# A new opening for a 32-batch attention and expert kernel: loads, first value rows, first body and row sends reordered

## The chip, the cores and the metric

One core of a Trainium2 chip (trn2) runs the whole program. The metric is the device time of one execution in microseconds; lower is better. TensorE is called PE here, VectorE DVE, ScalarE ACT, GpSimd POOL, and SP is the engine whose queue issues most DMAs.

## The reference

The input x is 32 batches of 256 tokens with 128 features, all float32. It is normalised over the features (xn), and two branches are added to it.

```python
xn = _layernorm(x)
x = x + attn(xn) + ffn(xn)

# attn, 8 heads of 128
q, k, v = xn @ Wq.T, xn @ Wk.T, xn @ Wv.T
g = -softplus(xn @ Wg.T + bg); G = cumsum(g)          # gates, along the 256 tokens
lam = softplus(xn @ Wdl.T + Lparam)                   # a weight per head and dyadic level of t - s
A = (q k / sqrt(128)) * exp(G_t - G_s) * lam[level(t - s)]   # for s <= t
out = layernorm((A @ v) @ Wo.T + xn) * ln_g + ln_b

# ffn, 8 experts, each token goes to one of them
logits = rms(xn) @ gate_w.T
out = silu(rms(xn) @ W1[e] + b1[e]) @ W2[e] + b2[e], e = argmax; times the largest softmax score
```

## The kernel before, in words

The program is written by hand, engine by engine; each engine runs its list in order and waits on semaphores. The weights are folded first: `mn_products` forms 8 products M of Wq and Wk and 8 products N of Wv and Wo on PE, from `wstage`, in four groups of four heads; ACT takes the high part of each (`weights_high`), DVE the rest (`weights_low`), so that float32 products run as three passes.

**One body a batch.** `body(b)` of each engine handles batch b: PE forms for three units (pairs of key and query halves) the `arguments` of the exponential (`arg`, from `val` and `level`), the `scores` (`sc`), the value products (`r_u`, into a bank of `misc`), and the weighted sum (`weigh`, `att` by `u` into `acc`); ACT does the exponentials (`exps`), DVE multiplies them with the scores (`products`). The same body already prepares batch b+1 (Z products, the transposed gates GT) and b+2 (the transposed rows T, the logits DL of gates and levels). The rounds that use the three banks of `misc` have a fixed order.

**Value rows.** For each batch the level weights and the gates have to be laid across partitions. ACT writes their high part (`value_high`), DVE the rest (`parts`) into `p2`, POOL splits the gates in three (`gate_parts` into `pg`), and SP sends all three to HBM and reads them back into `val` (`value_rows`). PE's first `arguments` of a body wait for that (`vrows`).

**The router.** The expert logits of all 8192 rows come from x transposed in HBM (`xT`, four pieces of 1 MB): `columns(c)` loads a piece, `router(c)` multiplies it, `turn_logits(c)` transposes the result. Two of the pieces lie in `wstage`, so they can only be loaded when the weight products are done.

**Rows and sort.** x comes in parts (`X_TILES`). DVE takes the statistics of 4 tiles of rows a body (`row_stats`), ACT and POOL normalise them. DVE's `sort()` is a generator: at three places of a body it does one piece of the expert sort. When the slots are known, POOL sends each normalised row to its slot in HBM (`send_rows`, an indirect DMA for each tile of 128 rows). `zero_rows` first fills that array with zeros, in four DMAs of SP. After body 15 the experts run, then bodies 16 to 31 add their results.

SP's list of bodies is serial: `value_rows(b+1)`, then zeros or expert weights, then the store of batch b-1, a wait for its landing, and the load of the residual of batch b+1:

```python
value_rows(b + 1)
if weights:
    expert_weights(b - 4)
elif isinstance(b, int) and b < SENT0:
    zero_rows(b)
store(b - 1, i - (1 - k), 1 - k, stored_half)
load_base(b + 1, 1 - k, loaded_half)
```

Of the kernel before, what the change touches and what calls it, by code (L numbers as in the profile page):

```python
# [21 lines left out]
ALU = mybir.AluOpType  # L22
# [36 lines left out]
BESIDE = ["U0", "U1", "GT", "U2", "U3", "T", "Z0", "Z1", "DL", "Z2", "Z3"]  # L59
BANKS = 3  # L60
# [51 lines left out]
def build(nc, a, out):  # L112
    ctx = ExitStack()
    with ctx:
# [64 lines left out]
        rowst = sb("rowst", [P, SENDS, XW])  # L179
        slotst = sb("slotst", [P, SENDS], U32)  # L180
# [72 lines left out]
        def rounds_of(b):  # L253

            if b is None:
                return PREPARE
            if isinstance(b, int) and b == NB - 1:
# [58 lines left out]
        w_in = sem("w_in")  # L316
        gate_in = sem("gate_in")
        wlog_in = sem("wlog_in")
        w2_in = sem("w2_in")
        wstage_in = sem("wstage_in")  # L320
# [83 lines left out]
        x_in = [sem(f"x_in{c}") for c in range(4)]  # L404
# [19 lines left out]
        W_IN = 7 * 16  # L424
# [3 lines left out]
        def _(sp):  # L428
# [13 lines left out]
            for dst, name in ((ident[:], "c_ident"), (gate[:, 0:E], "gate"), (rmsw[:], "rmsw")):  # L442
                sp.dma_start(dst, a[name]).then_inc(gate_in, 16)
            for dst, name in ((wlog, "wlog"), (zbias, "zbias")):
                sp.dma_start(dst[:], a[name]).then_inc(wlog_in, 16)
            columns(0)
            sp.dma_start(wstage[:], a["w4"].rearrange("k p d -> p k d")).then_inc(wstage_in, 16)
            columns(1)
# [3 lines left out]
            def zero_rows(b):  # L452

                sp.dma_start(rows_tiles[:, b * RT // SENT0:(b + 1) * RT // SENT0, :],
                             rowst[:, 0:1, :].broadcast_to([P, RT // SENT0, XW])).then_inc(zeroed, 16)
# [60 lines left out]
            sp.wait_ge(mn_full, 4)  # L516
            tiles(1)
            columns(2)
            columns(3)
            tiles(2)  # L520
            for dst, name in ((kP, "c_kP"), (tileid, "c_tile"), (lng, "lng"), (lnb, "lnb")):
                sp.dma_start(flat(dst), a[name]).then_inc(w_in, 16)
            for dst, name in ((before, "c_before"), (allones, "c_all"), (eid, "c_eid")):
                sp.dma_start(flat(dst), a[name].bitcast(BF16)).then_inc(w_in, 16)
# [3 lines left out]
            def body(b, i, k, stored_half, loaded_half, weights=False):  # L528

                if isinstance(b, int) and b == HALF - 1:  # L530
                    first_rows()
                value_rows(b + 1)
                if weights:
                    expert_weights(b - 4)
                elif isinstance(b, int) and b < SENT0:
# [5 lines left out]
            tiles(3)  # L541
            sp.wait_ge(zero_set, 1)
            zero_rows(0)
            body(1, 0, 1, False, False)
            body(2, 1, 0, False, False)
            body(3, 1, 1, False, False)
            for dst, name in ((b1t, "b1t"), (b2row, "b2row")):
# [44 lines left out]
        def _(pe):  # L592
# [6 lines left out]
            def mn_products():  # L599

                pe.wait_ge(wstage_in, 16)
                for k in range(4):
                    src = 2 * (k // 2)
                    for q in range(4):
                        h = 4 * (k % 2) + q
                        dst = (sc[:, k % 2] if k < 2 else arg_bank[k % 2].rearrange("p (h d) -> p h d", d=D))[:, q]
                        mm = nc.tensor.matmul(dst, wstage[:, src, h * D:(h + 1) * D], wstage[:, src + 1, h * D:(h + 1) * D],
                                              start=True, stop=True)
                    mm.then_inc(mn_full, 1)

            def gate_mean():
# [3 lines left out]
                nc.tensor.matmul(misc[:, 0, 0:E], ones128[:], gate[:, 0:E], start=True, stop=True).then_inc(gate_summed, 1)  # L615
# [18 lines left out]
            def ranks():  # L634

                pe.wait_ge(onehot_done, 1)
                pe.wait_ge(exp_done, 6)
# [49 lines left out]
            def arguments(b, k, n, first):  # L687
# [6 lines left out]
                if n == 0 and isinstance(b, int) and b == 2:  # L694
# [20 lines left out]
            def weigh(b, n, first, heads=range(H)):  # L715

                ks, qt = UNITS[n]
                if 0 in heads:
                    if n == 0 and not first:
                        pe.wait_ge(ln_step, 4 * b - 3)  # L720
                    if n == 0 and first:
                        pe.wait_ge(logit_out, 4)
# [11 lines left out]
            def body(b, k, first=False, left=NB, seam=False):  # L734

                c, kn = b + 1, 1 - k
                rest = not (first or seam)
                one, two = left >= 1, left >= 2
                first_heads, last_heads = range(H // 2), range(H // 2, H)
                if rest:  # L740
                    weigh(b - 1, 2, False)
                arguments(b, k, 0, first)
                if not seam:
                    scores(b, k, 0, first, (0,))
                    r_u(b, k, (0,))
                scores(b, k, 0, first, (1,))
# [5 lines left out]
                if first:  # L752
                    router(2)
                arguments(b, k, 1, first)
                r_u(b, k, (2, 3))
                if first:
                    turn_logits(2)
                scores(b, k, 1, first, (0,))
                scores(b, k, 1, first, (1,))
                arguments(b, k, 2, first)  # L760
                if first:
                    router(3)
                else:
                    weigh(b, 0, first, first_heads)
                scores(b, k, 2, first)
                if first:
                    turn_logits(3)
                if two:
                    r_turn(b, "T", b + 2)
                if first:  # L770
                    weigh(b, 0, first, first_heads)
# [4 lines left out]
                weigh(b, 0, first, last_heads)  # L776
                if one:
                    r_z(b, kn, (2, 3))
                if isinstance(b, int) and b == 1:
                    ranks()  # L780
                weigh(b, 1, first, first_heads)
                weigh(b, 1, first, last_heads)
# [42 lines left out]
            router(0)  # L825
            r_turn(None, "T0", 0)
            r_logits(None, "DL0", 0, "T0")
            turn_logits(0)
            mn_products()
            router(1)  # L830
            pe.wait_ge(mn_used, 1)
            r_z(None, 0, (0, 1))
            r_turn(None, "T1", 1)
            pe.wait_ge(mn_used, 2)
            r_z(None, 0, (2, 3))
            r_gt(None, 0)
            turn_logits(1)
            r_logits(None, "DL1", 1, "T1")
            pe.wait_ge(level_in, 32)
            pe.wait_ge(mn_used, 4)  # L840
            body(0, 0, first=True)
            for b in range(1, 4):
                body(b, b % 2)
            with pe.Fori(2, HALF // 2) as i:
# [14 lines left out]
        def _(act):  # L859
            nc.scalar.preload_act_table_set("natural_log_exp_and_others")  # L860
# [28 lines left out]
            def rows(b):  # L889

                if not isinstance(b, int) or 1 <= b <= STATS:
                    deviations(b + 1, FIRST - STEP + STEP * b, STEP)
                if not isinstance(b, int) or 2 <= b <= STATS + 1:
                    rms(b, FIRST - 2 * STEP + STEP * b, STEP)
# [14 lines left out]
            def weights_high():  # L909

                for k in range(4):
                    act.wait_ge(mn_full, k + 1)
                    if k < 2:
                        ins = nc.scalar.activation(m_p[:, 0, 4 * k:4 * k + 4, :], sc[:, k], ACT.Copy, scale=float(D) ** -0.5)
                    else:
                        ins = nc.scalar.copy(n_p[:, 0, 512 * (k - 2):512 * (k - 1)], arg_bank[k - 2])
                    ins.then_inc(mn_high, 1)
# [53 lines left out]
            def body(b, k, first=False, left=NB, early=False):  # L971
                c, kn = b + 1, 1 - k
                one, two = left >= 1, left >= 2
                if one:
                    softlog(None if first else b - 1, "DL1" if first else "DL", c)
                if early and not first:
                    rows(b)
                exps(b, k, 0, first)
# [4 lines left out]
                if not first:  # L983
                    out_rstd(b - 1)
                if not (isinstance(b, int) and b == HALF):
                    u_out(b, 1)
                if first:
                    deviations(1, EARLY, FIRST - EARLY)
                    logitsT_out(2)
                exps(b, k, 1, first)  # L990
                if one:
                    value_high(c)
                if first:
                    rms(0, 0, EARLY)
                    rms(1, EARLY, FIRST - EARLY)
                    normal_rows(EARLY, READY - EARLY)
                u_out(b, 3)
                if first:
                    logits_out(2)
                exps(b, k, 2, first)  # L1000
                if first:
                    logitsT_out(3)
                    logits_out(3)
                    rows(b)
# [8 lines left out]
                if isinstance(b, int) and b == 1:  # L1013
# [29 lines left out]
            logitsT_out(0)  # L1043
            act.wait_ge(wlog_in, 32)
            logits(None, "DL0")
            softlog(None, "DL0", 0)
            loglam(0)
            value_high(0)
            logits_out(0)
            weights_high()  # L1050
            z_out(None, (0, 1))
            logitsT_out(1)
            turn(None, "T1", 1)
            z_out(None, (2, 3))
            logits_out(1)
            logits(None, "DL1")
            body(0, 0, first=True, early=True)
            body(1, 1, early=True)
            with act.Fori(1, STATS // 2) as i:
# [612 lines left out]
```

## Time and profile before

| | |
|---|---|
| median of 3 runs | 761.68 us (759.67 to 763.84) |
| the profiled execution | 762.86 us, its span 760.7 us |
| PE busy | 729.6 us, 96% |
| DVE, ACT, POOL busy | 559.6, 546.8, 497.0 us |
| mean granted PE clock | 0.993 of full |

The span runs from the first to the last instruction; the 2.2 us between it and the time of the same execution lie outside. PE is the busiest engine by far. Busy shares are means over the whole program; what a change in the opening is worth is read from the stretches there.

### The profile page before, as it was taken

To read this page: it belongs to the slowest core of one execution; us is meant where nothing else is said; L and a number is where in the kernel's file an instruction comes from. 1 tells how busy PE (TensorE), PEld (TensorE's weight loads), DVE (VectorE), ACT (ScalarE), POOL (GpSimd) and SP (SyncE) were. 2 spreads that over 40 slices of the span, in tenths; PEclk is the share of its full clock that TensorE was granted. 3 is DMA by queue.
4 is the path that set the end of the run, shared out by engine and by line. 5 is a ranking of instruction groups with operands and counts; after the bars stand their busy time and mean duration, and the time that the engine had idled before them with its cause. 6 is when DMAs were issued, how large, how long until landed. Compare 5 with 4: busy or idle time off the path is not lost.

```text
span 760.7 us, 23528 instructions
## 1 busy us (share of the span) xinstructions
PE 729.6 (96%) x6923; PEld 667.0 (88%) x6923; DVE 559.6 (74%) x1312; ACT 546.8 (72%) x1639; POOL 497.0 (65%) x902
## 2 busy tenths in 40 slices
PE   5698999999999999999999999999999999999996
PEld 3477889898888999899999999899999999999985
DVE  5659898888888887875555554877777777878766
ACT  4587788888888887765666666777777777777663
POOL 1213447777777877447777775567777777776675
PEclk9899999999999999999999999999999999999999
DMA  6767436444444433332222221233333333333332
GB/s 255 247 168 189 108 88 177 127 124 123 112 111 111 116 85 86 89 92 72 72 70 70 70 73 44 71 91 96 91 96 103 101 94 99 95 96 103 83 102 66
DMA packets 105175, 81.12 MB, mean 107 GB/s; under 512 B 10024, under 2 KB 95261, under 8 KB 104611
## 3 DMA queue, kind: packets, MB, share of 16 engines
q1 hardware_dynamic: 101027, 71.97, 34.6%
q0 software_dynamic: 4096, 8.53, 4.2%
q8 instruction: 23, 0.38, 0.2%
q14 instruction: 29, 0.24, 0.1%
HBM read 45.67 MB, written 34.80 MB: 106 GB/s over the span
## 4 chain that ended last, share of the span: by engine, by line
PE 76%; DVE 9%; DMA 8%; ACT 3%; issue 3%; SPq 1%; DVEq 0%; ACTq 0%
PE acc L729 17%; PE arg L795 8%; PE misc L595 7%; PE misc L597 6%; PE misc L596 6%; PE arg L701 6%; PE sc L595 5%; PE sc L596 4%; PE sc L597 4%; PE acc L811 4%; PE misc L811 4%; DMA values_by_level<-p 4%; DMA val<-gates_by_part 4%; ACT expo L956 2%; DVE att L1192 2%
## 5 line engine op out<-in xcount | busy, mean ns | idle before, releaser
L956 ACT ACTIVATE expo<-arg,negG 128x128 f32<-128x128 f32 x768 | 209.0, 385 | 51.0 <-PE arg L701 48.1
L729 PE MATMUL acc<-u,att 128*128 128x128 f32 x1536 | 190.4, 277 | 0.1
L729 PEld LDWEIGHTS acc<-u,att 128*128 128x128 f32 x1536 | 180.2, 192 | 0.6 <-ACT logit L907 0.4
L1192 DVE TENSOR_TENSOR att<-sc,expo 128x512 f32<-128x512 f32 x192 | 123.2, 683 | 13.2 <-ACT expo L956 9.3
L1028 ACT ACTIVATE att<-arg,b1t 128x128 f32<-128x128 f32 x284 | 81.1, 369 | 56.5 <-PE arg L795 56.5
L866 ACT CAST z_p<-misc 128x512 fp32r<-128x512 f32 x128 | 75.2, 587 | 52.1 <-PE misc L597 44.8
L1145 DVE TENSOR_TENSOR z_p<-misc,z_p 128x512 fp32r<-128x512 f32 x128 | 85.2, 684 | 19.1 <-ACT z_p L866 18.7
L1473 POOL TENSOR_TENSOR idle<-idle 1x1 f32<-1x1 f32 x192 | 38.0, 198 | 86.6 <-ACT rstd L874 42.1
L595 PE MATMUL sc<-z_p,xT_p 128*128 128x512 f32 x192 | 81.2, 423 | 0.1
L701 PEld LDWEIGHTS arg<-val,level 117*128 117x128 f16 x2144 | 65.8, 96 | 14.4 <-issue 12.7
L595 PE MATMUL misc<-xT_p,m_p 128*128 128x256 f32 x256 | 77.3, 302 | 0.7 <-DVE z_p L1145 0.6
L1509 POOL DMA_INDIRECT rows_by_slot<-rowst,slotst x64 | 64.2, 1003 | 17.9 <-issue 17.6
L795 PE MATMUL arg<-att,w1cur 128*128 128x128 f32 x568 | 75.5, 276 | 0.1
L596 PE MATMUL sc<-z_p,xT_p 128*128 128x512 f32 x192 | 75.4, 393 | 0.0
L597 PE MATMUL sc<-z_p,xT_p 128*128 128x512 f32 x192 | 75.1, 391 | 0.0
L1521 POOL DMA_INDIRECT got<-y_by_slot,slotst x60 | 62.2, 1036 | 18.8 <-issue 18.5
L701 PE MATMUL arg<-val,level 117*128 117x48 f16 (+2 forms) x2144 | 71.1, 186 | 2.2 <-DMA val<-gates_by_part 1.7
L596 PE MATMUL misc<-xT_p,m_p 128*128 128x256 f32 x256 | 71.8, 281 | 0.0
L597 PE MATMUL misc<-xT_p,m_p 128*128 128x256 f32 x256 | 71.6, 280 | 0.0
L795 PEld LDWEIGHTS arg<-att,w1cur 128*128 128x128 f32 x568 | 69.0, 192 | 0.9 <-issue 0.5
L1482 POOL TENSOR_TENSOR pg<-gsum,consts 8x256 f16<-8x256 f32 x31 | 19.0, 611 | 61.7 <-DVE gsum L1170 56.9
L595 PE MATMUL misc<-n_p,xT_p 128*128 128x512 f32 x128 | 53.8, 420 | 2.2 <-DVE u L1157 2.2
(170 smaller groups left out, 1659.9 us busy)
## 6 DMA issues: line engine op xcount, KB each, us to landing
values_by_level<-p SPq DMA_DIRECT2D x64, 217.7 KB
val<-values_by_level SPq DMA_DIRECT2D x64, 217.7 KB
rows_by_slot<-rowst SPq DMA_DIRECT2D x4, 1188.0 KB, 7.2
xs<-rows_by_slot SPq DMA_DIRECT2D x71, 66.0 KB, 1.9
y_by_slot<-got SPq DMA_DIRECT2D x71, 64.0 KB, 1.5
out<-base SPq DMA_DIRECT2D x32, 128.0 KB, 1.9
w<-in_xT SPq DMA_DIRECT2D x2, 1024.0 KB, 8.3
wstage<-in_w SPq DMA_DIRECT2D x1, 2048.0 KB, 9.6
```

The source lines that it names most:

```text
L595: nc.tensor.matmul(dst, lhs(0), rhs(0), start=True, stop=False)
L596: nc.tensor.matmul(dst, lhs(0), rhs(1), start=False, stop=False)
L597: return nc.tensor.matmul(dst, lhs(1), rhs(0), start=False, stop=True)
L701: mm = nc.tensor.matmul(arg[:, half, :, t - at:end - at], level[:, x:x + P], val[:, :, t:end], start=(t == at), stop=True, skip_group_chec ...
L729: mm = nc.tensor.matmul(acc[:, qt, :], att[:, n, h, :], u[:, ks, h * D:(h + 1) * D], start=(h == 0 and n < 2), stop=(h == H - 1 and n != 1))
L795: mm = nc.tensor.matmul(arg_bank[q % 2][:, t * P:(t + 1) * P], w1cur[:, q % 2, t * P:(t + 1) * P], xfT[:, q % 2, :], start=True, stop=True)
L866: nc.scalar.copy(dst, src).then_inc(high_done, 1)
L956: ins = nc.scalar.activation(expo[:, m, h, :].rearrange("p (a c) -> p a c", a=2), arg[:, :, h, :], ACT.Exp, bias=negG[:, k, ks, h:h + 1])
L1028: ins = nc.scalar.activation(hT[:, q % 2, t * P:(t + 1) * P], arg_bank[q % 2][:, t * P:(t + 1) * P], ACT.Silu, bias=b1t[:, bass.ds(e, 1), t])
L1145: nc.vector.tensor_tensor(dst, src, as_f32(hi), ALU.subtract).then_inc(misc_used, 1)
L1192: nc.vector.tensor_tensor(att[:, n, 4 * half:4 * half + 4, :], sc[:, half], expo[:, m, 4 * half:4 * half + 4, :], ALU.mult).then_inc(mult_ ...
L1509: nc.gpsimd.indirect_dma_start(out=rows_dram, out_offset=bass.IndirectOffsetOnAxis(ap=slotst[:, q:q + 1], axis=0), in_=rowst[:, q, :], in_ ...
```

## The change

**Loads.** `wstage` comes in two halves, each with its own semaphore, ahead of the first piece of `xT`; `gate`, `rmsw` and `zbias` are issued by ACT. The second piece of `xT` follows the first value rows, the third the second value rows, and the fourth stands behind all of SP's body 1. x comes in six parts of 4, 4, 12, 12, 16 and 16 tiles instead of four of 4, 12, 12 and 36. The zeros of `p2` are written by POOL instead of DVE.

**First work.** PE turns the first rows ahead of `router(0)`, forms the weight products in pieces between other work, and does the scores of unit 0 and two value products ahead of the first `arguments`. The gates of batch 0 are split by POOL instead of DVE. Body 0 has its own text on each engine. Routers 2 and 3 move from body 0 to bodies 1 and 2.

**Sort and sends.** The sort starts four steps later and in smaller pieces, through bodies 2 to 5. Rows are sent in bodies 6 to 13, eight tiles a body, straight from `xn_all`, instead of bodies 4 to 14, six a body, from a copy. The bodies of POOL are written out instead of looped.

```diff
 FIRST, STEP, EARLY = 16, 4, 4
...
-SENDS, SENT0 = 6, 4
+SENDS, SENT0, ZEROS = 8, 6, 4
+TURNED = 4
-X_TILES = ((0, EARLY), (EARLY, FIRST), (FIRST, 28), (28, NT))
+X_TILES = ((0, EARLY), (EARLY, READY), (READY, 20), (20, 32), (32, 48), (48, NT))
...
+            def first_body():
+
+                scores(0, 0, 0, True, (0,))
+                r_u(0, 0, (0,))
+                scores(0, 0, 0, True, (1,))
+                r_u(0, 0, (1,))
+                pe.wait_ge(level_in, 32)
+                arguments(0, 0, 0, True)
+                r_gt(0, 1)
+                r_u(0, 0, (2, 3))
+                arguments(0, 0, 1, True)
+                scores(0, 0, 1, True)
+                router(1)
+                arguments(0, 0, 2, True)
+                turn_logits(1)
+                weigh(0, 0, True, range(H // 2))
+                scores(0, 0, 2, True)
...
+                if quarter:
+                    pe.wait_ge(ln_step, 4 * b - 3)
+                    router(b + 1)
                 arguments(b, k, 1, False)
...
             value_rows(1)
+            sp.wait_ge(mn_full, 4)
+            columns(2)
             tiles(3)
+            for dst, name in ((kP, "c_kP"), (tileid, "c_tile")):
+                sp.dma_start(flat(dst), a[name]).then_inc(w_in, 16)
...
             body(1, 0, 1, False, False)
+            columns(3)
             body(2, 1, 0, False, False)
+            tiles(4)
...
-            assert len(fills) == CONSTS
+            assert len(fills) == CONSTS - 1
...
+            nc.gpsimd.memset(p2[:], 0.0).then_inc(const_set, 1)
...
-                nc.gpsimd.tensor_copy(slotst[:, 0:many], slot[:, bass.ds(SENDS * n, many)]).then_inc(row_copy, 1)
-                nc.gpsimd.tensor_copy(rowst[:, 0:many, :], xn_all[:, bass.ds(SENDS * n, many), :]).then_inc(row_copy, 1)
...
+                for q in range(SENDS):
+                    nc.gpsimd.indirect_dma_start(out=rows_dram, out_offset=bass.IndirectOffsetOnAxis(ap=slot[:, at + q:at + q + 1], axis=0),
+                                                 in_=xn_all[:, at + q, :], in_offset=None).then_inc(row_out[q], 16)
```

**Three places, as the engines' lists have them.** SP from the zeros of its body 1 on, before:

```order
L454 DMA rows_by_slot<-rowst 128x18x132
L481 DMA out<-base 128x128 [waits y_step]
L481 DMA out<-base 128x128
L470 DMA base<-in_x 128x128 [waits base_out0]
L470 DMA base<-in_x 128x128
L494 DMA values_by_level<-p 72x6x258 [waits vhigh_done]
```

and in the changed kernel:

```order
L458 DMA rows_by_slot<-rowst 128x18x132
L485 DMA out<-base 128x128 [waits y_step]
L485 DMA out<-base 128x128
L474 DMA base<-in_x 128x128 [waits base_out0]
L474 DMA base<-in_x 128x128
L441 DMA wstage<-in_xT 128x2048
L498 DMA values_by_level<-p 72x6x258 [waits vhigh_done]
```

The fourth piece of `xT` now stands behind the zeros, the store and the wait for it. PE before the first `arguments` of batch 0, before (DL1, then the arguments; scores and value products come behind):

```order
L597 MATMUL misc<-xT_p,wlog_p 104x256
L701 MATMUL arg<-val,level 128x8x6 [waits vrows,mn_used,level_in]
L701 MATMUL arg<-val,level 128x8x6 x9
L701 MATMUL arg<-val,level 128x8x4
L701 MATMUL arg<-val,level 128x8x2
L701 MATMUL arg<-val,level 128x8x6 x10
L701 MATMUL arg<-val,level 128x8x2
L595 MATMUL sc<-z_p,xT_p 128x512
```

and in the changed kernel:

```order
L639 MATMUL acc<-ident,logitT 128x128 x3
L604 MATMUL sc<-z_p,xT_p 128x512 [waits mn_used]
L605 MATMUL sc<-z_p,xT_p 128x512
L606 MATMUL sc<-z_p,xT_p 128x512
L604 MATMUL misc<-n_p,xT_p 128x512 [waits misc_used]
L605 MATMUL misc<-n_p,xT_p 128x512
L606 MATMUL misc<-n_p,xT_p 128x512
L604 MATMUL sc<-z_p,xT_p 128x512 [waits misc_used]
L605 MATMUL sc<-z_p,xT_p 128x512
L606 MATMUL sc<-z_p,xT_p 128x512
L604 MATMUL misc<-n_p,xT_p 128x512 [waits misc_used]
L709 MATMUL arg<-val,level 128x8x6 [waits vrows,level_in]
```

Twelve products moved ahead of the wait for the value rows. POOL's sends in one body, before:

```order
L1504 COPY slotst<-slot 128x6 [waits zeroed,xn_done,sorted_,gpart_step]
L1505 COPY rowst<-xn_all 128x792
L1473 TENSOR_TENSOR idle<-idle 1x1 [waits row_copy]
L1509 DMA rows_by_slot<-rowst,slotst 9216x132 x6
L1552 TENSOR_TENSOR y<-y,lng 128x256 [waits ln_step,y_done]
```

and in the changed kernel:

```order
L1538 TENSOR_TENSOR pg<-grest,pg 8x256 [waits gpart_step]
L1521 TENSOR_TENSOR idle<-idle 1x1 [waits zeroed,xn_done,sorted_,gpart_step]
L1550 DMA rows_by_slot<-xn_all,slot 9216x132 x8
L1593 TENSOR_TENSOR y<-y,lng 128x256 [waits ln_step,y_done]
L1595 TENSOR_TENSOR y<-y,lnb 128x256 [waits y_step]
```

The two copies are gone, and eight sends stand where six stood.

## Rows read from the trace of the kernel before

**Rows 1.** Busy time by stretch: from:to, length, each engine's busy us; clock, DMA share, GB/s.
```profile
0.00:26.14 26.14, 15.20 (x95) 11.13 (x95) 15.47 (x50) 13.07 (x28) 2.13 (x13) 1.00 0.64 219
26.14:55.16 29.02, 23.78 (x200) 18.68 (x201) 16.27 (x46) 19.53 (x60) 4.93 (x12) 0.88 0.75 222
55.16:76.52 21.36, 18.82 (x181) 16.64 (x178) 19.21 (x45) 16.67 (x50) 9.04 (x17) 1.00 0.78 200
76.52:98.28 21.76, 19.88 (x179) 17.98 (x177) 18.66 (x51) 15.83 (x49) 8.99 (x16) 0.92 0.49 122
...
153.61:244.72 91.11, 89.96 (x882) 81.30 (x880) 75.93 (x186) 78.36 (x232) 72.11 (x117) 1.00 0.42 116
244.72:262.58 17.86, 17.86 (x176) 16.27 (x177) 14.52 (x37) 15.36 (x48) 14.16 (x23) 1.00 0.39 107
```

**Rows 2.** PE's longest wait behind its first instructions: total, times, longest.
```profile
PE acc L624 <- issue: 4.0, 1, 4.0
```

**Rows 3.** The first stretch of low granted clock (the last figures: clock, DMA share, GB/s).
```profile
33.00:39.30 6.30, 5.32 (x36) 3.13 (x37) 2.49 (x5) 3.43 (x12) 0.86 (x5) 0.50 0.84 247
```

**Rows 4.** The chain that ended last, its opening: start, us, what.
```profile
3.76 4.73 DMA w<-in_xT
...
10.56 0.63 PE misc L654 x2
...
19.00 3.49 DMA values_by_level<-p
...
28.61 0.23 PE sc L596
...
43.05 1.06 PE acc L624 x8
...
45.72 0.46 PE acc L631 x4
```

**Rows 5.** DVE's list in time: start, us, line, operation.
```profile
2.41 1.35 DVE L1085 MEMSET p<- 72x1548 uint32 x1 [0.27 <-issue]
...
6.20 0.86 DVE L1101 BATCH_NORM_STATS2 lnst<-xn_all 128x6 f32<-128x128 f32 x4
...
65.68 1.04 DVE L1177 TENSOR_TENSOR p<-lnlam,p 72x258 f16<-72x258 f32 x1
```

**Rows 6.** POOL's list in time.
```profile
29.02 0.61 POOL L1482 TENSOR_TENSOR pg<-gsum,consts 8x256 f16<-8x256 f32 x1 [17.37 <-DVE gsum L1170]
...
261.23 0.59 POOL L1473 TENSOR_TENSOR idle<-idle 1x1 f32<-1x1 f32 x1 [0.89 <-ACT rstd L874]
...
266.36 0.85 POOL L1505 COPY rowst<-xn_all 128x792 f32<-128x792 f32 x1
...
267.63 1.04 POOL L1509 DMA_INDIRECT rows_by_slot<-rowst,slotst  x1 [0.16 <-issue]
...
274.02 0.96 POOL L1509 DMA_INDIRECT rows_by_slot<-rowst,slotst  x1 [0.30 <-issue]
...
277.38 0.60 POOL L1469 COPY xnb<-xn_all 128x256 f32<-128x256 f32 x1
```

**Rows 7.** SP's DMA issues of body 1.
```profile
71.23 0.43 SPq L454 DMA_DIRECT2D rows_by_slot<-rowst  x1
71.70 4.32 SPq L481 DMA_DIRECT2D out<-base  x2
79.11 0.82 SPq L470 DMA_DIRECT2D base<-in_x  x2
```

**Rows 8.** DMA issues by line: times, KB each, median us to landing.
```profile
wstage<-in_xT SPq DMA_DIRECT2D x2, 1024.0 KB, 10.3
...
xn_all<-in_x SPq DMA_DIRECT2D x1, 256.0 KB, 2.8
```

**Rows 9.** The chain in body 8, value rows written and read back.
```profile
198.84 4.72 DMA values_by_level<-p
...
203.90 4.01 DMA val<-gates_by_part
```

More of the change, by code:

```diff
@@ L614, in gate_mean @@
                 pe.wait_ge(gate_scaled, 1)
-                nc.tensor.matmul(misc[:, 0, 0:E], ones128[:], gate[:, 0:E], start=True, stop=True).then_inc(gate_summed, 1)
+                nc.tensor.matmul(misc[:, 2, 0:E], ones128[:], gate[:, 0:E], start=True, stop=True).then_inc(gate_summed, 1)
             def router(c):
@@ L836, in _ @@
             r_gt(None, 0)
-            turn_logits(1)
             r_logits(None, "DL1", 1, "T1")
-            pe.wait_ge(level_in, 32)
+            turn_logits(0)
             pe.wait_ge(mn_used, 4)
-            body(0, 0, first=True)
-            for b in range(1, 4):
+            first_body()
+            for b in range(1, TURNED + 2):
                 body(b, b % 2)
-            with pe.Fori(2, HALF // 2) as i:
+            with pe.Fori(TURNED // 2 + 1, HALF // 2) as i:
                 body(2 * i, 0)
@@ L1046, in _ @@
             softlog(None, "DL0", 0)
+            weights_high(0)
             loglam(0)
             value_high(0)
-            logits_out(0)
[L1050 to L1059, printed above, removed]
+            weights_high(1)
+            weights_high(2)
+            z_out(None, (0, 1))
+            weights_high(3)
+            turn(None, "T1", 1)
+            logitsT_out(0)
+            z_out(None, (2, 3))
+            logits(None, "DL1")
+            logits_out(0)
+            softlog(None, "DL1", 1)
+            u_out(0, 1)
+            loglam(1)
+            first_body()
+            for b in range(1, TURNED + 2):
+                body(b, b % 2, early=True)
+            with act.Fori(TURNED // 2 + 1, STATS // 2) as i:
                 body(2 * i, 0, early=True)
@@ L1269, in body @@
                 next(sorting, None)
-                if stats and not first:
-                    if isinstance(b, int) and b == 3:
-                        dve.wait_ge(x_in[3], 16)
-                    row_stats(b + 2, FIRST + STEP * b, STEP)
+                if stats:
+                    part = X_PART.get(FIRST + STEP * b) if isinstance(b, int) else None
+                    if part is not None:
+                        dve.wait_ge(x_in[part], 16)
+                    row_stats(b + 3, FIRST + STEP * b, STEP)
                 if two:
@@ L1277, in body @@
                     z_out(b, (0, 1))
[L1278 removed]
+                products(b, k, 2, False)
                 if two:
@@ L1584, in body @@
                 if not first and not (isinstance(b, int) and b == NB - 1):
-                    if not half and not isinstance(b, int):
-                        for q in range(SENDS):
-                            pool.wait_ge(row_out[q], 16 * (b - SENT0))
-                    elif isinstance(b, int) and SENT0 < b <= HALF:
+                    if isinstance(b, int) and SENT0 < b <= HALF:
                         for q in range(SENDS):
```

365 lines of the change are left out of this document (184 added, 181 removed).

## The prediction

> **What bounds the kernel now.** I read the busy time by stretch first. A body late in the first half takes 17.86 us and PE is busy for all of it [rows 1]: PE is the bound, and the change takes no matmul away. So only what stands on top of PE's work can be won. The stretches are cut at the first `arguments` of a body. The opening takes 26.14 us before batch 0 has its arguments, with PE busy for 15.20. Body 0 takes 29.02, body 1 21.36, body 2 21.76, where 17.86 would do plus the router; bodies 3 to 5 take 55.33 (153.61 less 98.28), where three times 17.86 is 53.6; bodies 6 to 10 take 91.11, 1.8 above five such bodies [rows 1].
>
> PE's waits say what is on top in body 0: 4.0 us ahead of `router(2)` [rows 2], whose piece of `xT` is loaded late behind the weights, with 5.24 us of idle time in all (29.02 less 23.78) [rows 1]. Behind that wait the granted clock was at 0.50, the 1.2 GHz level, for 6.3 us of which PE worked 5.3 [rows 3]; at half rate that costs another 2.7. In body 2 the clock's mean was 0.92 [rows 1], again after an idle time.
>
> **The change, part by part.** Times are those of the profiled execution, 762.86 us with a span of 760.7; it is 1.2 above the median of 761.68.
>
> *Start to the first turned rows.* DVE's statistics of the first rows start at 6.20, behind the mean of the gate weights, for which every fill has to be done [rows 5]. From there T0 comes 4.36 later, at 10.56 [rows 4, 5]. Now the statistics come first, the 1.35 us fill of `p2` is gone from DVE [rows 5], and the rows, whose load is the first issued (at about 0.8), need 2.8 us to land [rows 8]. Start 3.6, so T0 at about 7.9: 2.7 earlier. This rests on POOL's fill of `p2`, 3096 elements where DVE had 1548, since ACT and PE wait for all fills before they begin. No row shows a POOL fill. Nearest are its copy, 792 elements in 0.85 us (1.07 ns each, so 3.3 us, done at about 4.2, hidden), and its two-input operation on float16, 256 in 0.61 (2.4 ns, 7.4 us, done at 8.3, which would give back all 2.7) [rows 6]. A fill reads nothing, so I take the copy's rate. The Trainium skill (GPSIMD Engine Reference, Elementwise side-by-side cycle accounting) states about 2.6 cycles an element for a two-input operation; at its 1.2 GHz the fill would take an estimated 6.7 us, and by that the forecast would end 2 us later.
>
> *To the first arguments.* From the end of `parts` (19.00) to the arguments (26.14) are 7.1 us of transfers [rows 1, 4]. `parts` moves up by the 2.7 and by some 0.7 more, as DVE no longer splits the gates first: it ends near 15.6, the value rows land near 23. PE is not there yet. Following its new list with the durations of the old (DL0, 24 weight matmuls, Z, T1, router 0, Z, GT, DL1, each behind its casts on ACT and DVE) I get to the scores at 22.5, and with twelve scores and value products of 0.23 [rows 4], 2.8 us, to the arguments at 25.3. That is 0.8 earlier than 26.14, with 2.8 us of work already done and one router (1.06 and 0.46 [rows 4]) still to come.
>
> *Body 0.* Router 2 and 3 leave it (3.0 us, moved, not saved), router 1 comes in. I walk the list with the same durations and find waits of 0.8 (exponentials of unit 0), 0.4, 0.4 and 0.9 (turned rows, late on DVE behind 12 tiles of statistics): 2.5 in place of 5.2 idle, and body 1, with 2.5 us of idle time in it, kept its clock at 1.00 [rows 1]. Body 0 then takes 19.4, body 1's arguments come at 44.7 instead of 55.16: **-10.5**, of which 3.0 are only postponed.
>
> *Body 1.* 17.86, router 2 and its turning 1.5, and 1.5 of waits (ACT is behind with the row norms of batch 0, which were spread out before): 20.9 against 21.36: **-0.5**.
>
> *Body 2, the new wait.* `router(3)` needs the fourth piece of `xT`, and this load now stands on SP behind the zeros, the store of batch 0, the wait for it, and the residual load. Before, with the same zeros in the same place: `parts` ended at 66.7, zeros were issued at 71.23, the store's two issues took 4.32 behind them, and the next load was issued at 79.11, done at 79.93 [rows 5, 7]. So the load comes 13.2 after the end of `parts`, and lands 4.7 later if it is like the first piece [rows 4], which shared its time: +17.9. PE needs it sooner: in my walk body 2's arguments come 8.8 after the end of `parts` (9.8 before [rows 1, 5]), and the router 3.7 behind those (0.7 of arguments, the same twelve products, 0.2 for the gates): +12.5. **PE stops for 5.4 us** in front of `router(3)`, and nothing behind it in PE's list can pass. The late landing would be 10.3 [rows 8], a stop of 11; the least is what the old distance gives, 4.4. After the 4.0 us wait of body 0 the clock cost 2.7; here PE would resume nearer the end of the low stretch, so I add 2.0 (0 to 3.5, half of the 7 us at half rate to which a mean of 0.88 over body 0 amounts [rows 1]). Body 2: 19.4 + 5.4 + 2.0 = 26.8 against 21.76: **+5.0**. Without the stop it would be about 20.1, since DVE has only two small sort pieces there.
>
> *Bodies 3 to 5.* Three bodies, the rank matmuls (0.45), and some 2.1 of waits for DVE's sort pieces, which fell into bodies 1 to 3 before: 56.2 against 55.33: **+0.9**.
>
> *Bodies 6 to 13, the sends.* A send takes 1.28 us with its gap (267.63 to 274.02 in five steps) and the copies about 1.3 [rows 6]. Two sends more, the copies less: POOL's body grows from 16.75 (261.23 to 277.98 [rows 6]) to about 18.3, just over PE's 17.86. In eight bodies it falls 3.5 to 4 us behind; SP waits for its sum before storing, but stands idle behind that until the next value rows, so I take this as hidden. What is not: in body 8 writing and reading the value rows took 4.72 and 4.01 [rows 9], the last step ahead of PE's arguments; the 1.8 over five bodies [rows 1] is that, 0.36 a body. Sends now run 1.2 us longer into the reads. I take **+1.5** over all, from -1.8 (the waits vanish) to +5.
>
> The sum: -10.5 - 0.5 + 5.0 + 0.9 + 1.5 = **-3.6**. From 762.86 that is 759.3, from the median 758.1. I forecast **758.1 us** as a median.
>
> **The rivals.**
> *The fourth piece comes in time.* The zeros may drain faster, or PE come later than I walk it. For it: router 2 and 3 need not wait for each other, and a PE delay anywhere in bodies 0 and 1 that SP does not share shrinks the stop. Against: the order on SP is serial and the 7.9 us from the zeros to the residual load are measured. Then body 2 takes 20.1: -3.6 - 6.7 = -10.3, **751.4**.
> *The opening does not get faster.* POOL's fill is slow, or the weight halves land late, and the chain of casts keeps PE where it was: +3, so **761.1**; no change.
> *The sends decide.* Eight sends make POOL the slowest engine: each of the eight bodies waits for value rows whose gates or read are late. Body 6 to 13 then follow POOL's 18.3 with a longer read, about 19.4 each, 155.2, against 144.7 before (91.11 and three times 17.86 [rows 1]): +10.5 in place of 1.5, **767.1**, slower. It gets slower by more than 0.5% once those bodies exceed some 19.2. Against it: the gates are split before the sends, not behind them. A late landing of the fourth piece (11 us stop) would alone only bring the kernel back to 763.
>
> **How the numbers follow.** A measurement of this kernel can tell about 0.5% (3.8 us) from no change. Forecast case 0.45, its own range 754 to 762; fourth piece in time 0.25; opening not faster 0.18; sends decide 0.12. Faster: half of the first, most of the second: 0.48. Slower: the last, and a little of the others: 0.14. The rest, 0.38, is no change. The range, 750 to 764.5, reaches over the second and third cases and leaves the last out.
>
> **What the profile of the changed kernel would show.** Right: T0 near 8, arguments of batch 0 near 25 with scores ahead of them, body 1's near 45; one wait of PE of 4 to 7 us at the router in body 2 ended by a load of `xT`, with a low clock behind it; body 6's arguments near 149 instead of 153.6; POOL without idle time in bodies 6 to 13. Wrong: no such wait; T0 later than 9.5; bodies 6 to 13 above 18.5; another long wait in bodies 0 or 1, where ACT carries the row norms I could only walk.

## The result: no faster, 763.0 us

The changed kernel took 763.01 us in the median (761.62 to 768.42, 12 runs), the kernel before 759.70 (757.25 to 763.84, 12 runs, the three shown above among them). The ratio is 1.0054 with a 95% interval of 1.0034 to 1.0074: slower by 2.6 to 5.6 us, where I had forecast 758.1, a gain. The 763.0 us lie inside the range that I gave, 750 to 764.5, but on the other side of the kernel before. Two things have to be kept apart here: the changed kernel ended 0.6 us above the profiled execution of before (763.43 against 762.86), and that execution was itself 3.2 above the median of its kernel.

The stretches of the changed kernel, cut at the same places as [rows 1] (from:to, length, each engine's busy us, clock, DMA share, GB/s):

```profile
0.00:25.77 25.77, 15.87 (x95) 13.51 (x95) 14.67 (x49) 13.71 (x28) 8.40 (x19) 1.00 0.66 211
25.77:45.14 19.37, 17.57 (x178) 14.72 (x178) 14.35 (x47) 16.82 (x53) 5.75 (x17) 1.00 0.88 253
45.14:65.86 20.72, 19.85 (x191) 17.09 (x188) 16.39 (x39) 18.71 (x58) 8.32 (x19) 1.00 0.48 119
65.86:94.06 28.20, 21.13 (x191) 17.60 (x188) 16.15 (x39) 16.06 (x50) 7.10 (x14) 0.88 0.46 129
94.06:153.68 59.62, 55.22 (x531) 49.35 (x530) 53.50 (x133) 46.88 (x141) 22.46 (x44) 1.00 0.57 152
153.68:298.07 144.39, 143.82 (x1411) 130.53 (x1408) 117.81 (x279) 121.70 (x361) 118.10 (x173) 1.00 0.42 117
298.07:316.01 17.94, 17.94 (x178) 16.32 (x176) 15.24 (x32) 13.21 (x39) 7.10 (x11) 1.00 0.27 75
```

Read against [rows 1], in us (batches 6 to 13 took 144.70 before, from 153.61 to 298.31; the last line is what then remains of the spans of 760.7 and 761.5):

| stretch | before | forecast | after |
|---|---|---|---|
| to the first arguments | 26.14 | 25.3 | 25.77 |
| body 0 | 29.02 | 19.4 | 19.37 |
| body 1 | 21.36 | 20.9 | 20.72 |
| body 2 | 21.76 | 26.8 | 28.20 |
| bodies 3 to 5 | 55.33 | 56.2 | 59.62 |
| bodies 6 to 13 | 144.70 | 146.2 | 144.39 |
| all behind | 462.4 | 462.4 | 463.4 |

Up to body 1 the forecast holds to 0.5 us. It misses by 1.4 in body 2 and by 3.4 in bodies 3 to 5, was 1.8 too dear for the sends, and had nothing for the 1.0 at the end. That last line is easy to overlook: a body that PE alone bounds takes 17.94 us now, 17.86 before.

PE's longest waits in the changed kernel (total, times, longest):

```profile
PE acc L632 <- DMA wstage<-in_xT: 6.8, 1, 6.8
PE misc L604 <- DVE xT_p L1176: 5.1, 6, 1.7
PE misc L623 <- POOL gate L1645: 5.0, 1, 5.0
PE misc L662 <- POOL xnb L1517: 2.7, 1, 2.7
PE arg L709 <- ACT expo L983: 2.0, 3, 0.9
PE arg L709 <- DMA val<-gates_by_part: 1.4, 3, 0.8
...
```

The first is the forecast stop ahead of `router(3)`; those for `gate` and `xnb` lie in the opening. The second is PE waiting for the low half of the turned rows: of its 5.1 us, 3.45 stood in bodies 3 to 5, as 1.09, 0.64 and 1.72. The chain that ended last shows how the first came about (start, us, what):

```profile
56.26 1.06 DVE p L1208
57.34 3.72 DMA values_by_level<-p
61.08 0.28 SPq L502
61.39 0.72 SPq L516
62.16 0.43 SPq L458
62.63 3.65 SPq L485
66.32 4.30 DMA out<-base
70.63 0.34 SPq L474
71.02 0.43 SPq L474
71.49 4.76 DMA wstage<-in_xT
76.25 0.24 issue
76.50 1.93 PE acc L632 x8
```

From the end of `parts` (57.32) SP writes and reads value rows, issues the zeros (62.16), the store (62.63), waits for its landing (to 70.62), issues the residual load, and only at 71.49 the fourth piece of `xT`. PE stood at `router(3)` from 69.68 to 76.50. Around it the clock was at 0.50, the 1.2 GHz level:

```profile
72.89:79.72 6.83, 3.23 (x31) 1.58 (x32) 0.00 (x0) 0.87 (x3) 1.11 (x2) 0.50 0.35 139
```

PE resumed at 76.50, so 3.2 us of its work ran at half the rate, which cost 1.6.

### The profile page after: what moved, and what is told of

The parts are those of the page before. It is cut to its first block, busy times and chain, and to the rows that moved or that the text cites. A ratio compares the mean times of both kernels' runs of the same rounds, so it can differ in the third digit from the quotient of the medians.

```text
span 761.5 us, 23107 instructions
## 1 busy us (share of the span) xinstructions
PE 728.8 (96%) x6922; PEld 667.2 (88%) x6923; DVE 556.1 (73%) x1312; ACT 547.0 (72%) x1643; POOL 489.7 (64%) x888
## 4 chain that ended last, share of the span: by engine, by line
PE 80%; DVE 7%; DMA 6%; ACT 4%; issue 2%; SPq 1%; POOL 0%; ACTq 0%; DVEq 0%; POOLq 0%
PE acc L737 18%; PE arg L819 8%; PE misc L604 7%; PE misc L606 7%; PE misc L605 7%; PE arg L709 6%; PE sc L604 5%; PE sc L605 5%; PE sc L606 5%; PE acc L835 4%; PE misc L835 4%; ACT expo L983 2%; DMA val<-gates_by_part 2%; DVE att L1223 2%; DMA gates_by_part<-pg 1%
## 5 line engine op out<-in xcount | busy, mean ns | idle before, releaser
L1550 POOL DMA_INDIRECT rows_by_slot<-xn_all,slot x64 | 62.9, 982 | 18.3 <-issue 18.3
L1562 POOL DMA_INDIRECT got<-y_by_slot,slotst x60 | 62.3, 1039 | 18.7 <-issue 18.4
L604 PE MATMUL misc<-n_p,xT_p 128*128 128x512 f32 x128 | 53.6, 418 | 1.0 <-DVE u L1188 1.0
```

What stands on the lines that cost most here:

```text
L604: nc.tensor.matmul(dst, lhs(0), rhs(0), start=True, stop=False)
L1550: nc.gpsimd.indirect_dma_start(out=rows_dram, out_offset=bass.IndirectOffsetOnAxis(ap=slot[:, at + q:at + q + 1], axis=0), in_=xn_all[:, a ...
```

## The experiments

My theory after the result: the late fourth piece takes the opening's gain (8 us), the waits for turned rows and gates in bodies 3 to 5 another 3 to 4, and the 0.08 us in each PE-bound body belongs to where the buffers lie. The rivals are named with each run. All ratios below are to runs of the kernel before on the same chip; as the runs were made on several chips, whose times differ by up to 2 us, the ratios compare better than the times.

**The two kernels again.** No edit.

> The kernel before once more, unchanged, with a profile of its own on the chip of the next runs. The profiled execution behind the forecast took 762.86 us, 3.2 above the median of 759.7 over twelve executions. First account: that execution held a second stretch of low clock (3.4 us at 90.6) that most executions lack, so the median here is near 759.7, the ratio 1.000, and a PE-bound body takes 17.86 us. Second account: the 3.2 us are spread over the bodies or lie outside the span; then the profile here shows the same two low stretches and the bodies differ in length.

758.47 us (12 runs), 0.9981 [0.9969, 0.9994]: two sets of runs of the same kernel can differ by 0.2%. It is the first account in its essence, though the second low stretch was only the smaller part of the difference: the profiled execution took 759.33, body 0 in it 26.76 and body 2 20.19, against 29.02 and 21.76 in [rows 1]; PE's wait ahead of `router(2)` was 2.0 us, not 4.0 [rows 2], and the clock of body 0 was 0.94, not 0.88. In body 2 PE waited for the low half of the turned rows for 1.88 us in the first trace and 1.91 in the second. Behind this wait the clock was at 0.50 in the first and at 1.00 in the second; the two lines, in this order:

```profile
90.60:94.00 3.40, 3.40 (x18) 3.40 (x18) 2.38 (x5) 0.47 (x1) 0.00 (x0) 0.50 0.70 179
88.94:92.50 3.56, 3.56 (x31) 3.56 (x32) 3.30 (x7) 1.72 (x4) 0.00 (x0) 1.00 0.73 194
```

PE-bound bodies took 17.86. So the execution that I had walked through was dearer by 3.8 us in just the two bodies that the change touches.

> The changed kernel once more, unchanged. Near 763.0 us, ratio 1.004 to 1.005, with a stop of PE of 6 to 7 us ahead of router(3) in body 2. A body that only PE bounds took 17.94 us in its trace against 17.86 before: if that belongs to the program it is 17.94 here too, if it belongs to the chip or the execution it is the same here as in the kernel before run on this chip.

763.80 us (9 runs), 1.0059 [1.0039, 1.0079]. The stop is there again (6.80), and the bodies at 17.94. At the end of body 4 PE waited 2.2 us for the gates of body 5, in the first trace 0.81; no low clock followed.

**The fourth piece early.**

```diff
             columns(2)
             tiles(3)
+            columns(3)
...
             body(1, 0, 1, False, False)
-            columns(3)
```

> The changed kernel with one line moved: the load of the fourth piece of xT is issued in body 0, behind the load of the third piece and of the x rows, not in body 1 behind zeros, store and residual load. Theory: the stop of 6.8 us ahead of router(3) and the 1.6 us that PE then loses at the low clock go, body 2 falls from 28.2 to about 20, and the time from 763.0 to about 754.6 (ratio to the kernel before 0.993). Rival: the load was only the last of several late things (DVE's sums, the logits): then another wait stands in body 2, it stays above 24, and the time is 759 or more. Second rival: two pieces together delay the third piece or the value rows, and the loss comes back in body 1 (above 22).

755.49 us (7 runs), 0.9945 [0.9924, 0.9966]: 8.3 below the changed kernel (763.80) on the same chip. Body 2 of it:

```profile
66.03:85.96 19.93, 19.68 (x191) 17.04 (x189) 16.16 (x39) 16.05 (x50) 7.18 (x14) 1.00 0.51 128
```

Body 2 fell from 28.10 to 19.93, its clock is at 1.00, and body 1 stayed at 20.70: both rivals are out. One load in a wrong place on SP was worth the whole gain of the opening, 6.8 us of standing still and some 1.4 of low clock.

**Where the buffers lie.** The change makes `rowst` and `slotst` smaller, and all buffers behind them move down, `xT_p` and `z_p` among them, the operands of the products that run as three passes. An unused buffer behind the two moves them up again:

```diff
         slotst = sb("slotst", [P, 4], U32)
+        spacer = sb("spacer", [P, 5 * XW + 2])
```

> The changed kernel with an unused buffer of 2648 bytes a partition behind the two smaller buffers, so that every later buffer lies at the address that it has in the kernel before. If the 0.08 us more per PE-bound body (17.94 against 17.86) come from the addresses, bodies take 17.86 and the time is some 2 us lower, 761. If not, bodies stay as in the changed kernel and the time is within 0.5 us of it.

761.09 us (12 runs), 1.0021 [1.0008, 1.0033]. Bodies of 17.89: lower, but not 17.86. (The time is 2.7 us below that of the changed kernel on the same chip, and 0.05 a body explains about half of that; the rest is not accounted for, and the runs of the two kernels overlap.) The expectation had the address wrong: each buffer starts at a multiple of 32 bytes, so with this edit the later ones lay 32 bytes above their place in the kernel before. That made the remainder of the address by 128 the thing to test: `xT_p` and `z_p` lie at remainder 96 in the kernel before, 32 in the changed one (`xT_p` starts there at byte 144928), 0 here.

Next, with the early piece as base, 64 bytes only:

```diff
+        spacer = sb("spacer", [P, 16])
```

> The kernel with the early fourth piece (755.5 us), and 64 unused bytes a partition behind the two smaller buffers. The turned rows and Z then lie 96 bytes past a multiple of 128, as in the kernel before (bodies of 17.86 us); in the changed kernel it is 32 (17.94), with the unused 2648 bytes it was 0 (17.89). If this remainder decides, bodies take 17.86 and the time falls by 24 to 27 times 0.08, to about 753.4. If the distance itself decides, they stay at 17.94 and the time at 755.5.

754.94 us (6 runs), 0.9938 [0.9920, 0.9956]. Bodies of 17.86: it is the remainder, not the distance. Where in the body the 0.08 us lie is less plain. One group of products follows it here (a stretch of 90 us in the second half: busy us, mean ns of one), first the changed kernel's third pass of Z:

```profile
L606 PE MATMUL misc<-xT_p,m_p 128*128 128x256 f32 x40 | 11.3, 282 | 0.0
```

The same pass with the 64 bytes:

```profile
L607 PE MATMUL misc<-xT_p,m_p 128*128 128x256 f32 x42 | 11.7, 279 | 0.0
```

But in the last run below, at remainder 64, the same group is at 282 ns again and the bodies still take 17.86. So the length of the body shows the effect, and this group does not locate it.

The whole time fell by 0.6 only, the ratio hardly, not by the 2 expected. In the second half 1.1 us of it are there; in bodies 6 to 13 they are not: these took 145.4, with waits of 0.2 to 0.6 for gates at four of the arguments, against 144.6 with the slower bodies. My first reading was POOL, by one operation that it does once a body:

```profile
181.31 0.39 POOL L1518 COPY xnb<-xn_all 128x256 f32<-128x256 f32 x1
...
272.82 0.39 POOL L1518 COPY xnb<-xn_all 128x256 f32<-128x256 f32 x1
```

These are five bodies in 91.51 us: with eight sends POOL takes 18.3 us a body, more than PE's 17.86. But that POOL holds PE back here is not shown, and three things speak against it. From the arguments of body 8 to those of body 13 PE took 91.30 itself, so the rows do not say which follows which. Bodies 12 and 13, still with eight sends each, took 17.87 and 17.86. And with all edits together (below, the same remainder) POOL fell from 0.7 us behind the arguments of body 8 to 1.9 behind those of body 13, while bodies 6 to 13 took less than the 144.6:

```profile
142.48:286.27 143.79, 143.43 (x1411) 130.20 (x1408) 121.86 (x280) 121.43 (x361) 117.90 (x172) 1.00 0.43 121
```

Waits of 0.2 to 0.6 for gates stand in these bodies in both traces of the kernel before too, where POOL sends six and waits for ACT in each body. They come and go from one execution to the next, so one trace cannot tell what the faster bodies are worth beside the sends.

The same on the kernel before: 64 bytes the other way, to remainder 32.

```diff
         slotst = sb("slotst", [P, SENDS], U32)
+        spacer = sb("spacer", [P, 16])
```

> The kernel before with 64 unused bytes a partition behind the same two buffers, so that the turned rows and Z lie 32 bytes past a multiple of 128 as in the changed kernel, not 96. Nothing else differs. If the remainder costs what the other kernels show, its PE-bound bodies take 17.94 in place of 17.86 us and its time is 2 us above the kernel before, ratio 1.002 to 1.003. If the changed kernel's 17.94 came from anything else in it, bodies stay at 17.86 and the ratio at 1.000.

760.93 us (12 runs), 1.0026 [1.0014, 1.0038], bodies of 17.92 to 17.94. Nothing but the place of the later buffers was touched, so the remainder alone costs the kernel before what the changed one pays for it.

**Bodies 3 to 5.** DVE's list of body 5 in the changed kernel, up to the turned rows for which PE waited 1.72 us:

```profile
142.83 1.05 DVE L1208 TENSOR_TENSOR p<-lnlam,p 72x258 f16<-72x258 f32 x1
143.57 0.83 DVE L1389 TENSOR_TENSOR rank<-rank,carry 128x512 f32<-128x512 f32 x1
144.43 0.82 DVE L1390 TENSOR_TENSOR rank<-rank,small 128x512 f32<-128x512 f32 x1
145.28 0.88 DVE L1146 BATCH_NORM_STATS2 lnst<-xn_all 128x6 f32<-128x128 f32 x4
...
146.82 0.42 DVE L1176 TENSOR_TENSOR xT_p<-misc,xT_p 128x256 fp32r<-128x256 f32 x1
```

A sort piece of 1.7 us and the row statistics stand ahead of them. The piece moved behind (on the early piece's kernel):

```diff
-                next(sorting, None)
                 if stats:
...
                 if two:
                     turn(b, "T", k)
+                next(sorting, None)
```

> The kernel with the early fourth piece (755.5 us), and the middle sort piece of each body on DVE moved behind the low half of the turned rows. There PE waited for that low half 1.08 us in body 3, 0.68 in body 4 and 1.72 in body 5, 3.5 in all. Theory: the sort piece ahead of it makes it late; then these waits fall below 0.5 in all, bodies 3 to 5 go from 59.5 to some 56.5, and the time to about 752.5. Rival: what follows on DVE (casts of Z, the third products) is then late by the same piece, PE waits there instead, and the time stays within 0.7 of 755.5. Second rival: the statistics of four tiles are what makes it late; then the waits stay where they are.

756.36 us (6 runs), 0.9948 [0.9932, 0.9963]: nothing won. The waits for turned rows in bodies 3 to 5 did go; but at the end of body 4 a longer one for gates came (the 3.0), and a low clock behind it, in body 5:

```profile
PE arg L709 <- DMA val<-gates_by_part: 4.7, 4, 3.0
```

```profile
125.76:146.67 20.91, 20.26 (x176) 17.64 (x177) 15.80 (x37) 14.83 (x45) 4.06 (x10) 0.92 0.33 94
```

Neither the theory nor the rival as I had written them. This trace is of the slowest of the six runs (758.65), so the wait and the clock may be smaller in the others. The wait of 2.96 us is for the gates of body 5, read behind a write that was issued just after 1.5 MB of other loads (1 MB of x rows, 0.5 MB of biases):

```profile
110.39 0.79 SPq L437 DMA_DIRECT2D xn_all<-in_x  x1
111.23 1.88 SPq L557 DMA_DIRECT2D b1t<-in_b1t  x1
113.15 0.43 SPq L557 DMA_DIRECT2D b2row<-in_b2row  x1
113.83 0.81 SPq L498 DMA_DIRECT2D values_by_level<-p  x2
114.78 1.34 SPq L510 DMA_DIRECT2D gates_by_part<-pg  x1
119.54 2.10 SPq L502 DMA_DIRECT2D val<-values_by_level  x2
121.68 0.79 SPq L516 DMA_DIRECT2D val<-gates_by_part  x1
```

**The loads moved.** Again on the early piece's kernel:

```diff
             body(1, 0, 1, False, False)
+            tiles(4)
             body(2, 1, 0, False, False)
-            tiles(4)
+            tiles(5)
             body(3, 1, 1, False, False)
-            tiles(5)
-            for dst, name in ((b1t, "b1t"), (b2row, "b2row")):
-                sp.dma_start(flat(dst), a[name]).then_inc(late_in, 16)
...
                 body(2 * i + 1, i, 1, False, False, weights=True)
+            for dst, name in ((b1t, "b1t"), (b2row, "b2row")):
+                sp.dma_start(flat(dst), a[name]).then_inc(late_in, 16)
             body(12, 6, 0, False, False)
```

> The kernel with the early fourth piece (755.5 us), and the last two loads of x rows issued one body earlier each, the expert biases (0.5 MB) only ahead of body 12. Before it, the last x rows and the biases (1.5 MB) were issued 2 to 3 us ahead of the value rows of body 4, and PE waited 0.66 us (2.2 in the second trace of the changed kernel) for the gates of body 5. Theory: that wait goes, nothing else changes: 0.7 lower, about 754.8. Rival: the loads collide with the value rows of body 2 or 3 instead: the wait moves to the arguments of body 3 or 4, no change.

754.66 us (6 runs), 0.9927 [0.9910, 0.9944]. Body 4 went from 19.64 to 18.78 and the wait for its successor's gates is gone; nothing came in bodies 2 and 3. As the theory had it in the trace; the difference of the times (0.8) is within their spread.

**The sends.** POOL's copies put back ahead of the eight sends:

```diff
+                nc.gpsimd.tensor_copy(slotst[:], slot[:, at:at + SENDS]).then_inc(row_copy, 1)
+                nc.gpsimd.tensor_copy(rowst[:], xn_all[:, at:at + SENDS, :]).then_inc(row_copy, 1)
+                pool.wait_ge(row_copy, 2 * (b - SENT0) + 2)
```

(with the wait for the sends of the body before, `rowst` and `slotst` for eight rows, and 32 unused bytes that keep the remainder at 32).

> The kernel with the early fourth piece (755.5 us), and POOL's copies of the eight rows and slots put back ahead of the sends. A POOL body in the sends then takes some 1.8 us more than its 18.03. Theory: POOL has no slack left at eight sends, it falls 1.9 us behind PE in each of the eight bodies, of which the distance between gates and arguments hides 3 to 5 us in all, so bodies 6 to 13 grow by 8 to 11 us and the time to about 764. Rival, the forecast's view: the gates are split ahead of the sends and the delay is hidden to the end; then the time stays under 757.

761.13 us (12 runs), 1.0022 [1.0006, 1.0037], between the theory's 764 and the rival's 757. POOL took 19.5 us a body, 1.6 more than PE; bodies 6 to 13 took 148.2 in place of 144.6 and body 14 19.44. Of the 12.8 us that eight such bodies put POOL behind (8 times 1.6), PE shows 5.1 up to body 15, and some 7 stay hidden; POOL's copy of `xnb` started 1.0 us behind the arguments of body 7 and 7.3 behind those of body 13. So the forecast's view that a lag of 3.5 to 4 us is mostly hidden holds: at the arguments of body 10 it was 4.5 us, and bodies 6 to 9 had taken 72.85 us together, against 72.36 in the early piece's kernel. The cover has an end, though: bodies 13 and 14 took 19.5 and 19.4, POOL's own pace.

**All edits together**, then without the sort edit, then with 32 unused bytes in place of 64:

> The kernel with the early fourth piece and all three further edits together: 64 unused bytes, the x rows earlier and the biases later, the middle sort piece behind the turned rows. Alone, moving the sort piece took away the 3.5 us of waits for turned rows, but PE then waited 2.96 us for the gates of body 5 and its clock fell behind that (0.92 over the body). Theory: that wait came from the 1.5 MB of x rows and biases ahead of the value rows of body 4; with these moved it stays under 0.5, bodies 3 to 5 take some 56 to 57 us against 58.7 with the loads alone moved, and the time is about 752.5. Rival: the gates are late because the value parts on DVE and SP's reads come later relative to PE; then a wait of 1 us or more stands at the arguments of body 4 or 5 again, and the time is that of the next kernel or above it.

750.58 us (5 runs), 0.9891 [0.9873, 0.9908]. Bodies 3 to 5 took 19.20, 18.15 and 19.31, 56.7 in all, with no wait above 0.5 and the clock at 1.00. PE's waits of the whole run, without the three longest groups, which lie almost wholly ahead of body 2:

```profile
...
PE misc L605 <- DVE xT_p L1177: 1.5, 2, 0.9
PE misc L605 <- DVE negG L1214: 1.3, 1, 1.3
PE misc L605 <- DVE u L1189: 1.2, 1, 1.2
PE misc L605 <- DVE z_p L1177: 0.9, 2, 0.5
...
```

Only the last line shown, 0.9 us, stands in bodies 3 to 5.

> The same without the sort edit: early fourth piece, 64 unused bytes, loads moved. From 755.5: 0.8 less by the loads, 0.5 less by the bytes (bodies at 17.86 again, but in the sends POOL's 18.0 to 18.2 a body takes most of that back): about 754.2. The sort edit is worth the difference to the kernel above.

752.14 us (5 runs), 0.9905 [0.9890, 0.9920], bodies 3 to 5 58.6. The sort edit, worth nothing alone, is worth 1.6 us once the loads are out of the way (1.9 in these bodies of the traces), though the two intervals overlap. The wait for gates at body 5 is gone with the loads moved and the sort piece still late, which is the theory and not its rival: the gates were late by the loads.

> The kernel with all edits (750.6 us), with 32 unused bytes in place of 64: the turned rows and Z lie 64 bytes past a multiple of 128, the one remainder in steps of 32 not yet seen. Remainders 96, 0 and 32 gave bodies of 17.86, 17.89 and 17.94 us. If the fetch of a row prefers whole 64-byte pieces, 64 goes like 0: 17.89, and some 0.7 us more in all (751.3). If the cost rises with the distance from 96, it goes like 0 or 32: 17.89 to 17.94, 751.3 to 752.6. Nothing I know of makes it faster than 17.86.

751.90 us (5 runs), 0.9889 [0.9869, 0.9908], on another chip whose runs of the kernel before were 2 us longer too. Bodies of 17.86: remainder 64 is as good as 96, against both branches of what I expected. The group of products shown above is at 282 ns here.

## Why the prediction was wrong

*The opening* came out within 0.5 us: T0 at 8.24 (forecast 7.9), arguments of batch 0 at 25.77 (25.3), of batch 1 at 45.14 (44.7). POOL's fill, whose price no row of before had:

```profile
0.79 2.67 POOL L1642 MEMSET p<- 72x3096 f16 x1 [0.29 <-POOLq L1699]
```

That is 0.86 ns an element (spans on POOL are rough), under my lower bound of 3.3 us. The page that I had cited in the Trainium skill (GPSIMD Engine Reference, Elementwise side-by-side cycle accounting) also states 1.03 cycles an element for its shortest loop bodies (k of 2 or less), its 2.6 being what two inputs cost; at its 1.2 GHz that is an estimated 2.66 us, and this trace agrees with that line and not with the one that I had picked.

*What it gave* was over-priced, and this is the second step that failed. "-10.5" was counted from one execution whose body 0 had a 4.0 us wait and 2.3 us more than a second execution of the same kernel shows. Against that one (53.65 to 45.14) it is 8.5. The rows themselves could warn of it: [rows 1] has a low clock in body 0, behind a wait that the prediction itself put down to a late load, and again in body 2, and the profiled execution lay above the median that stood beside it.

*Body 2* was the right mechanism in the right place, 12.4 us from the end of `parts` to PE's stop (forecast 12.5) and 4.76 of landing (4.7). Only SP's chain was 1.0 longer. The wait was 6.8 instead of 5.4, the clock cost 1.6 instead of 2.0. By the experiment the stop cost 8.3 us. The rival with the piece in time was not what happened.

*Bodies 3 to 5: this is the step that failed most.* The forecast was +0.9 and the result +4.3, 59.62 against 55.33. "Some 2.1 of waits for DVE's sort pieces" were 3.5, and beside them stood waits for the gates of body 5 (0.81 in the one trace, 2.2 in the other), which the forecast did not have at all. PE's idle time in the three bodies went from 1.09 to 4.40 us. I had looked at the moved loads only where PE reads them; the last 1.5 MB are read much later, but are issued 3 us ahead of value rows that PE needs at the end of the same body. These two causes are 2.2 of the miss of 3.4; 0.2 is the remainder, and the last 1.0 lies in PE's busy time, 55.22 where the step had 53.6 and 0.45, which no run separates. With both causes out of the way the three bodies take 56.7. That this is near the 56.2 of the step is partly luck: they have 1.1 us of idle time where the step had 2.1 of waits, and 55.6 busy.

*The sends* cost nothing that shows, where I took +1.5: 144.39 against 144.70, and 143.66 against 144.81 in the second pair of traces. POOL did take 18.2 to 18.4 us a body, as forecast, but it fell only about 2 us behind over the sends, from 0.5 ahead of the arguments of body 7 to 1.3 behind those of body 13, and the waits for gates were not longer than before. The rival that the sends decide did not come.

*Not in the forecast:* 0.08 us in every PE-bound body, 1.0 over the stretch from batch 14 on and about as much again ahead of it. The diff showed the two smaller buffers; I read them as memory freed.

None of these misses alone turns the sign: in the spans the forecast of -3.6 less the 3.4 of bodies 3 to 5 is still no loss. They add up to 0.5 - 0.2 (bodies 0 and 1) + 1.4 + 3.4 - 1.8 + 1.0 = 4.3, which is, but for rounding, the distance between -3.6 forecast and +0.8 in the spans. Against the median comes the base: 759.7 and not 761.68 is what the kernel before takes. The profiled execution of before lay 3.2 above its median, that of the changed kernel only 0.4 above its own; so +0.6 between the two is +3.3 between the medians.

## What to carry to other kernels

A load that is moved has two prices: when its reader gets it, and what is queued behind it on its engine and beside it in the DMA engines; list for each queue what stands between the new place and the next transfer that the bound engine waits for. Take the base of a sum from more than one execution, above all if a low clock stands behind one of its waits: the same wait may leave the clock alone in the next. And when a diff resizes a buffer, look at the addresses of those behind it, and compare the length of a body that nothing disturbs.

## What the runs showed of the hardware

The length of a PE-bound body hangs a little on where its buffers start. With `xT_p`, `z_p` and all buffers behind `slotst` at a remainder of 96 or 64 bytes by 128, an undisturbed body took 17.86 us; at 0 it was 17.89, at 32 17.92 to 17.94. The remainders 96 and 32 were seen on both kernels, 0 and 64 on the changed one only. The Trainium skill (SBUF — State Buffer, Operand start alignment) states that an operand must start at a multiple of its element's size; all four places do, and the runs show that they are not equally fast. Which of the buffers is the one that matters, and why 64 and 96 are alike, stays open: all were moved together.

Low clock stood behind the wait of 6.8 us in body 2 (mean 0.88 over the body), behind the 2.96 us at the arguments of body 5 with the sort edit alone (0.92), behind the 2.0 us ahead of `router(2)` in the second trace of the kernel before (0.94), and behind the 1.88 us in body 2 of its first trace (0.92). The same wait of body 2, 1.91 us in the second trace, left the clock at 1.00, and so did the 2.2 us ahead of body 5 in the second trace of the changed kernel and the waits of 0.7 to 1.7 us in bodies 3 to 5 of the early piece's kernel. So neither is a wait's price its length alone, nor does its length tell whether the clock falls; what does stays open here.
